# Reordering z, v copies, scatters and router input in a retention and mixture-of-experts kernel

### What is the reference?

```python
x = x + retention(layernorm(x))       # per head: scores*decay @ v, norm over V, * silu(g), Wo
z = layernorm(x)
assign = argmax(z @ centroids.T)      # 8 experts
xn = layernorm(z) * ln_g[assign] + ln_b[assign]
x = x + z + relu(xn @ W1[assign] + b1[assign]) @ W2[assign] + b2[assign]
```

### What does the change do?

Both halves of z stand ahead of the v copies on ScalarE; the two copies of the first batch's v go to VectorE. On GpSimd the scatters stand behind the last gate and no longer between the two powers (in step 7 behind both powers, with the wait for the row numbers between the powers). The router's logits come from x2, turned in place of z2, times centroids from which their mean over the 128 features has been taken; that leaves out the factor 1/sigma per token, which changes no argmax. The last chunk's choice stands ahead of its z2 on VectorE.

```diff
 # GpSimd, step
                 if prev:
                     gate(n - 1, 2)
-                    if cur:
-                        gate(n - 1, 3)
-                if prev2:
+                if prev2 and (next1 or not cur):
                     rows_ready(n - 2)
+                if prev and cur:
+                    gate(n - 1, 3)
+                if prev2 and (next1 or not cur):
+                    to_bucket()
                 if cur:
                     rstd_heads(n, 0)
-                if prev2:
+                    if prev2 and not next1:
+                        rows_ready(n - 2)
+                    rstd_heads(n, 1)
+                if prev2 and cur and not next1:
                     to_bucket()
-                if cur:
-                    rstd_heads(n, 1)
 # ScalarE, step
                 if cur:
                     normalise_heads(n, 0)
+                    normalise_heads(n, 1)
                 if next1:
-                    copy_v(n + 1)
+                    copy_v(n + 1, 2, v_high_done)
+                    copy_v(n + 1, 3, v_high_done)
                 if prev and next1:
-                    copy_z2(n - 1, bankU[0][0])
+                    copy_x2(n - 1, bankU[0][0])
...
                     copy_logits(n - 1, bankU[0][0])
-                if cur:
-                    normalise_heads(n, 1)
 # TensorE
-            def turn_z2(n, bank):
-                pe.wait_ge(z2_done, n + 1)
+            def turn_x2(n, bank):
+                pe.wait_ge(x2_done, n + 1)
...
-                    mm = pe.matmul(bank[:, 256 + b * E:256 + (b + 1) * E], z2T[:, b, :], cen[:, :], start=True, stop=True)
+                    mm = pe.matmul(bank[:, 256 + b * E:256 + (b + 1) * E], x2T[:, b, :], centred[:, :], start=True, stop=True)
...
             step(0, 0, False, False, True, True, True)
...
+            pe.matmul(bankU[0][0][:, 256:256 + E], cst[:, C_ONES], cen[:, :], start=True, stop=True).then_inc(cen_mm, 1)
             pe.wait_ge(wo_in_sem, 16)
+            pe.wait_ge(cen_done, 1)
             step(1, 1, False, True, True, True, True)
 # VectorE
+            def copy_v(n, i):
+
+                eng.wait_ge(v_mm, 4 * n + i + 1)
+                eng.tensor_copy(v_sb[:, 0, 512 * i:512 * i + 512], ring[i][:, :]).then_inc(v_low_done, 1)
...
+                if not cur:
+                    choose(n - 1)
                 if prev:
                     eng.wait_ge(z_rstd, 2 * n - 1)
...
                     eng.wait_ge(z2_done, n)
+                if next1:
+                    copy_v(n + 1, 0)
+                    copy_v(n + 1, 1)
...
             step(0, False, False, True, True, True)
+            eng.wait_ge(cen_mm, 1)
+            eng.scalar_tensor_tensor(out=centred[:, :], in0=bankU[0][0][:, 256:256 + E], scalar=-1.0 / HID, in1=cen[:, :],
+                                     op0=ALU.mult, op1=ALU.add).then_inc(cen_done, 1)
...
-            choose(NC - 1)
             place_tokens(NC - 1, bankA)
```

More of the change, by code:

```diff
@@ L111, in preln_retention_moe_kernel @@
         cen = sb("cen", [P, E])
+        centred = sb("centred", [P, E])
         lng = sb("lng", [P, E])
@@ L133, in preln_retention_moe_kernel @@
         z2 = sb("z2", [P, B, HID])
-        z2T = sb("z2T", [P, B, P])
+        x2T = sb("x2T", [P, B, P])
         rows = sb("rows", [P, B, ROW])
@@ L214, in preln_retention_moe_kernel @@
         qk_mm, rot_mul, rot_add = sem("qk_mm"), sem("rot_mul"), sem("rot_add")
-        v_mm, v_done = sem("v_mm"), sem("v_done")
+        v_mm, v_low_done, v_high_done = sem("v_mm"), sem("v_low_done"), sem("v_high_done")
         qkT_mm, qkT_done = sem("qkT_mm"), sem("qkT_done")
@@ L222, in preln_retention_moe_kernel @@
         z_var, z_rstd, z_nb, z2_done, rn_done, rs_done = (sem(n) for n in ("z_var", "z_rstd", "z_nb", "z2_done", "rn_done", "rs_done"))
-        z2T_mm, z2T_done, lg_mm, lg_done = sem("z2T_mm"), sem("z2T_done"), sem("lg_mm"), sem("lg_done")
+        cen_mm, cen_done = sem("cen_mm"), sem("cen_done")
+        x2T_mm, x2T_done, lg_mm, lg_done = sem("x2T_mm"), sem("x2T_done"), sem("lg_mm"), sem("lg_done")
         filled = sem("filled")
@@ L468, in weigh_heads, with copy_x2 @@
                 a.then_inc(za_done, 1)
-            def copy_z2(n, bank):
-                act.wait_ge(z2T_mm, n + 1)
-                act.activation(z2T[:, :, :].rearrange("p b t -> p (b t)"), bank[:, 0:B * P], ACT.Copy).then_inc(z2T_done, 1)
+            def copy_x2(n, bank):
+                act.wait_ge(x2T_mm, n + 1)
+                act.activation(x2T[:, :, :].rearrange("p b t -> p (b t)"), bank[:, 0:B * P], ACT.Copy).then_inc(x2T_done, 1)
             def copy_logits(n, bank):
@@ L476, in copy_logits, with copy_v @@
                 act.activation(logit[:, :, :].rearrange("p b e -> p (b e)"), bank[:, 256:256 + B * E], ACT.Copy).then_inc(lg_done, 1)
[L478 to L481, removed]
+            def copy_v(n, i, done):
+                act.wait_ge(v_mm, 4 * n + i + 1)
+                act.activation(v_sb[:, i // 2, 512 * (i % 2):512 * (i % 2) + 512], ring[i][:, :], ACT.Copy).then_inc(done, 1)
             def copy_qk(n):
@@ L509, in step @@
                     copy_logits(n - 1, bankU[0][0])
-                if cur:
-                    normalise_heads(n, 1)
                 if not next1:
-                    copy_z2(n - 1, bankB)
+                    copy_x2(n - 1, bankB)
                 if not cur:
@@ L525, in _ @@
             open_gate(0, False)
-            copy_v(0)
+            for i in range(4):
+                copy_v(0, i, v_low_done if i < 2 else v_high_done)
             x_high(1)
@@ L631, in turn_qk @@
                     pe.wait_ge(rot_add, 4 * n + i + 1)
-                    pe.wait_ge(v_done, 4 * n + i + 1)
+                    pe.wait_ge(v_low_done if i < 2 else v_high_done, 2 * n + i % 2 + 1)
                     for p in range(HP):
@@ L701, in update_state @@
                 mm.then_inc(st_mm, 1)
-            def turn_z2(n, bank):
-                pe.wait_ge(z2_done, n + 1)
+            def turn_x2(n, bank):
+                pe.wait_ge(x2_done, n + 1)
                 for b in range(B):
-                    mm = pe.transpose(bank[:, b * P:(b + 1) * P], z2[:, b, :], ident)
-                mm.then_inc(z2T_mm, 1)
+                    mm = pe.transpose(bank[:, b * P:(b + 1) * P], x2[:, b, :], ident)
+                mm.then_inc(x2T_mm, 1)
             def logits(n, bank):
-                pe.wait_ge(z2T_done, n + 1)
+                pe.wait_ge(x2T_done, n + 1)
                 for b in range(B):
-                    mm = pe.matmul(bank[:, 256 + b * E:256 + (b + 1) * E], z2T[:, b, :], cen[:, :], start=True, stop=True)
+                    mm = pe.matmul(bank[:, 256 + b * E:256 + (b + 1) * E], x2T[:, b, :], centred[:, :], start=True, stop=True)
                 mm.then_inc(lg_mm, 1)
@@ L761, in step @@
                         pe.wait_ge(z_done, 2 * n + 1)
-                        turn_z2(n - 1, bankU[0][0])
+                        turn_x2(n - 1, bankU[0][0])
                 elif cur:
                     pe.wait_ge(sc_done, 4 * n + 3)
-                    turn_z2(n - 1, bankB)
+                    turn_x2(n - 1, bankB)
                 else:
                     pe.wait_ge(lg_done, n - 1)
-                    turn_z2(n - 1, bankB)
+                    turn_x2(n - 1, bankB)
                     logits(n - 1, bankB)
@@ L990, in step @@
                     eng.wait_ge(z2_done, n)
+                if next1:
+                    copy_v(n + 1, 0)
+                    copy_v(n + 1, 1)
+                if prev:
                     if prev2:
```

### What does the profiler show before the change?

One profiled execution on the slowest core, in us unless ns is written; L12 is line 12 of the kernel. 1 busy time (PEld: TensorE's weight loads), 2 busy tenths in 40 slices (PEclk: granted clock), 3 DMA queues, 4 the chain that ended last, 5 costly groups with the idle time before them and its releaser, 6 DMA issues.

```text
span 319.6 us, 7287 instructions
## 1 busy us (share of the span) xinstructions
PE 267.1 (84%) x2347; PEld 247.4 (77%) x2347; DVE 217.3 (68%) x761; ACT 174.4 (55%) x402; POOL 173.3 (54%) x200
## 2 busy tenths in 40 slices
PE   0899979998998999899989989997808326999991
PEld 0769868987997998799879879996808226999990
DVE  3499837766965776596577758654725544999991
ACT  3841794668349456935863694567075012666640
POOL 3067608653982787197368809845283620454462
PEclk9999999999999999999999999999957855999997
DMA  7999999999100001000000000100000004333310
GB/s 234 352 412 382 436 392 384 385 386 376 56 34 2 0 2 36 0 0 34 0 0 0 34 0 2 36 2 2 0 34 0 34 35 104 89 104 97 91 48 2
DMA packets 19212, 36.90 MB, mean 115 GB/s; under 512 B 2273, under 2 KB 8548, under 8 KB 18800
## 3 DMA queue, kind: packets, MB, share of 16 engines
q1 hardware_dynamic: 17680, 33.33, 29.6%
q0 software_dynamic: 1504, 3.22, 3.0%
HBM read 15.08 MB, written 21.92 MB: 116 GB/s over the span
## 4 chain that ended last, share of the span: by engine, by line
PE 51%; ACT 15%; issue 11%; POOL 10%; DVE 8%; DMA 3%; SPq 1%; POOLq 0%; ACTq 0%; DVEq 0%
PE bankU L690 9%; ACT z L449 8%; POOL out L421 7%; PE bankA L671 7%; PE bankU L626 5%; PE bankU L685 5%; ACT qkT L486 3%; PE bankA L566 2%; PE bankB L699 2%; POOL small L315 2%; PE bankC L699 2%; PE bankC L566 2%; PE bankA L567 2%; PE bankA L568 2%; PE bankC L568 2%
## 5 line engine op out<-in xcount | busy, mean ns | idle before, releaser
L331 POOL TENSOR_TENSOR yT<-yT,sg 128x512 f32<-128x512 f32 x30 | 37.9, 1285 | 57.3 <-ACT yT L466 57.3
L449 ACT ACTIVATE z<-bankU,small 128x128 f32<-128x128 f32 x128 | 46.9, 505 | 23.1 <-POOL small L320 23.1
L315 POOL TENSOR_TENSOR small<-small,half_row 128x8 f32<-128x8 f32 (+3 forms) x34 | 41.1, 1208 | 27.2 <-DVE small L900 10.2
L421 POOL DMA_INDIRECT out<-sg,w_raw x23 | 22.3, 970 | 31.2 <-DVE sg L1095 30.9
L897 DVE BATCH_NORM_STATS2 st_u<-bankU 128x6 f32<-128x128 f32 x128 | 26.9, 281 | 15.0 <-PE bankU L690 15.0
L466 ACT ACTIVATE yT<-bankU,gn 128x256 f32<-128x256 f32 x64 | 30.1, 573 | 6.2 <-PE bankU L626 6.2
L690 PE MATMUL bankU<-v_sb,prob 128*128 128x128 f32 x256 | 32.6, 281 | 0.0
L690 PEld LDWEIGHTS bankU<-v_sb,prob 128*128 128x128 f32 x256 | 29.9, 192 | 1.8
L548 ACT ACTIVATE qkT<-w 128x512 f32 x23 | 14.5, 629 | 25.5 <-PE bankU L822 13.8
L1083 DVE TENSOR_SCALAR sg<-bankU,b_cur 128x128 f32<-128x128 f32 x92 | 25.9, 344 | 2.7 <-PE bankU L822 1.7
L626 PE MATMUL bankU<-cst,z 128*128 128x128 f32 x128 | 17.4, 295 | 11.6 <-ACT z L449 11.6
(11 more groups left out here) (204 smaller groups left out, 721.7 us busy)
## 6 DMA issues: line engine op xcount, KB each, us to landing
bucket<-fill SPq DMA_DIRECT2D x8, 2112.0 KB, 20.9
w<-in_w SPq DMA_DIRECT2D x2, 2048.0 KB, 21.4
w_raw<-bucket SPq DMA_DIRECT2D x23, 132.0 KB, 2.1
w_raw<-in_wqkvg SPq DMA_DIRECT2D x3, 512.0 KB, 4.9
cst<-in_constants SPq DMA_DIRECT2D x1, 1536.0 KB, 9.5
bucket<-fill SPq DMA_DIRECT2D x1, 924.0 KB, 20.6
x_all<-in_x SPq DMA_DIRECT2D x2, 384.0 KB, 7.9
cst<-in_constants SPq DMA_DIRECT2D x1, 768.0 KB, 6.3
```

The source lines that it names most:

```text
L315: return pool.tensor_tensor(out_ap, in_ap, half_row[:, 0:in_ap.shape[1]], ALU.pow)
L331: pool.tensor_tensor(y, y, sg[:, ds(n % 2, 1), 2 * j:2 * j + 2, :].rearrange("p a h n -> p (a h n)"), ALU.mult).then_inc(y_done, 1)
L421: pool.indirect_dma_start(out=out.rearrange("b t d -> (b t) d"), in_=eout[:, k % RING, :], in_offset=None, out_offset=bass.IndirectOffsetO ...
L449: a = act.activation(z[:, b, h * V:(h + 1) * V], bankU[b][h % 2][:, (h // 2) * V:(h // 2 + 1) * V], ACT.Identity, scale=rs_u[:, b, h:h + 1 ...
```

### How long did it take before?

| what | value |
|---|---|
| median of 3 runs | 322.0 us (319.83 to 322.12) |
| the profiled execution | 321.37 us, span 319.6 us |
| busy: TensorE, VectorE, ScalarE, GpSimd | 84%, 68%, 55%, 54% |
| TensorE's granted clock, 50 to 223 us | 1.00 |
| the same, 223 to 262 us | 0.76 |
| one loop step, from one turn of z to the next | 160.95 to 189.53 us |
| the last v projection of that step ends | 183.5 us |

### What was predicted before the run?

The prediction took TensorE to bound the loop, with one 1.53 us wait in each 28.6 us step. Its terms, 10.5 - 0.5 + 4.4 + 3 = 17.4 us saved, gave 304.6 us, range 300 to 311.

### Did it help?

The kernel now needs 1.9% more time.

The change made the kernel slower: a median of 327.27 us (4 runs, 326.6 to 328.66) against 321.6 us (4 runs) for the kernel before; the ratio is 1.0187, 95% interval 1.0162 to 1.0213. Of the later experiments, the one with all v copies on ScalarE had one slow run, over 1.5% above its fastest, which is the profiled one and is left out of its median. The profiled execution took 326.68 us, its span is 324.9 us.

| stretch | before, us | after, us | difference |
|---|---|---|---|
| start to the first turn of z | 46.95 | 47.76 | +0.81 |
| first to last turn of the loop (6 steps) | 170.89 | 181.92 | +11.03 |
| last turn of the loop to the plan's end | 43.37 | 36.50 | -6.87 |
| the experts | 58.39 | 58.72 | +0.33 |

What follows compares the result with a forecast made beforehand.

Steps and rivals of the forecast that it cites:

- The step that failed: Loop: the turn of z follows the scores at once, gaining 1.5 us in each of seven steps, 10.5 us.
- The strongest slower way that was named: Loop: later first z delays v and qk copies and scores some 4 us in seven steps, 28 us; slower 0.03.
- The tail's terms: Tail: first power precedes the wait for row numbers, 4.4 us; last chunk's router turn starts from x2, 3 us.
- The first step's term: Step 0: counted among the seven steps gaining 1.5 us each; centring costs some 0.5 us once.

### Why was the prediction wrong?

- **The main cause.** The change removed TensorE's wait at the turn of z and thereby started GpSimd's gate multiplies on top of the router's choice on VectorE. Two of the choice's operations, 0.17 us before, took 1.28 and 1.21 us; TensorE waited 1.99 us for the first rotation behind the choice before it could do the rank; and behind the wait its granted clock was 0.57 for 3.9 us. A loop step took 30.84 us in place of 28.58: 0.46 us more waiting, 1.80 us more busy time. An idle multiply put on GpSimd beside the choice, in the kernel before, stretched a choice operation from 0.17 to 0.84 us with no data in common. With the choice alone moved ahead of the score masks, where no gate runs, the changed kernel took 306.73 us in place of 327.27, with steps of 27.01 us and no wait; that one is called the repaired kernel here.
- **The step that failed:** "The turn of z follows the scores at once: 1.5 us in each of seven steps, 10.5 us." The first half held: the wait at the turn is gone, and in the first loop step, which has no choice, the step took 26.66 us in place of 28.26. The second half, that the 1.5 us are then gained in each step, took every other engine's duration over from the old schedule. It had no term for what the earlier turn would set beside what, and in place of a gain the six steps lost 11.03 us. VectorE's choice had ended 0.4 us ahead of the gates; moving TensorE by 1.5 us used that margin up. The forecast checked that ScalarE and the copies would be in time and not what else would run earlier. Without the collision the term was right: a step of the repaired kernel is 1.57 us shorter than before.
- **The trace before showed it.** In the tail, the timeline of all engines had the choice itself in such a collision:

```profile
245.00 1.27 POOL L331 TENSOR_TENSOR yT<-yT,sg 128x512 f32<-128x512 f32 x1 [1.75 <-ACT yT L466]
...
245.07 1.23 DVE L939 TENSOR_TENSOR route<-route 128x16 f32<-128x16 f32 x1
```

  And in every loop step GpSimd's last two gates ran beside the first two operations of merging the head statistics, which took up to 0.96 and 1.31 us in place of 0.17, as GpSimd's timeline and VectorE's show:

```profile
170.34 2.52 POOL L331 TENSOR_TENSOR yT<-yT,sg 128x512 f32<-128x512 f32 x2
```

```profile
170.89 0.77 DVE L865 TENSOR_TENSOR small<-st_u 128x8 f32<-128x8 f32 x1
171.58 1.31 DVE L866 TENSOR_TENSOR small<-st_u 128x8 f32<-128x8 f32 x1
```

  An operation on 16 numbers that takes 1.23 us while its neighbours take 0.17 is a wait, though the row calls it busy time. The Trainium skill, SBUF — State Buffer, section "Who interferes with whom", says that a VectorE instruction with two SBUF inputs contends with a GpSimd instruction that reads SBUF, and that a reduction does not. This trace agrees: the two-input operations of the choice stretched to 1.28 us, its reductions stayed at 0.17.
- **The strongest slower way that was named**, v and qk copies pushed back by the later z until the time ends near 332 us, did not happen: in the loop the scores waited for no copy and ran into the turn of z without a wait. The time ended on the slower side by another way, and that 327.27 lies near that 332 is chance.
- **The tail's terms nearly held.** Forecast were 4.4 us for the power that no longer waits for the row numbers and 3 us for the router's turn from x2; the tail gained 6.87 us, although the choice collided there too (5 us for its seven operations). By themselves both terms came out smaller. The router's part alone, in the kernel before, gained 1.9 us (319.21 against 321.14), with the centring's cost in it. With the scatters put back between the powers the repaired kernel lost 3.9 us (310.67 against 306.73): the tail's turn of z waited 7.97 us in place of 3.45, while the loop kept its steps of 27 us. In the loop the scatters' move is worth nothing.
- **The first step's term was mis-sized.** The forecast gave step 0 its 1.5 us too, less 0.5 us for the centring. But in step 0 the powers come late, z ahead of the v copies makes TensorE wait 2.17 us for those copies, its granted clock behind that wait was 0.65 (42.83 to 47.76 us), and the first turn of z came 0.81 us later than before. With the old order in step 0 alone the repaired kernel went from 306.73 to 303.60 us.
- **VectorE's share of the v copies is needed:** with all four on ScalarE the repaired kernel took 310.92 us in place of 306.73.

The moves were sound, then: with the choice moved out of the collision the kernel takes 306.73 us, 4.5% less than before and close to the 304.6 us forecast.

### What carries over to other kernels?

Removing the wait that paces a loop moves all that hangs on it: list the operations of the other engines that start earlier and see what they then run beside, above all VectorE operations with both inputs in SBUF beside a GpSimd operation. Look in the trace for a small operation that once takes five times its usual time; it names a collision that a shift can bring into every step. Where two engines collide, moving the short, needed work out of the way (306.73 us) can be worth more than holding the long one back (313.14 us).

### What did the runs show that was not expected?

The granted clock fell behind quite short waits, and their length alone did not decide. At the turn of z in the loop, waits of 1.53 and 1.88 us left it at 1.00 and one of 2.24 us brought it down; at the rank, in the kernel with 11 idle operations on VectorE ahead of the rotations, 1.34 and 1.43 us left it at 1.00, 1.45 us (twice) and 1.48 us brought it down. These lengths lie so near each other that something besides the length may have decided; 1.34 and 1.43 us were the last and the first of the five steps. Behind waits of 1.45, 1.99 and 2.24 us a fall went with 1.45, 1.80 and 1.63 us of added busy time in a step, about as much again as the wait or somewhat less. What sets the difference between the two places was not settled; the matmuls on either side of the wait are others, and no run changed those alone.
